# Mixture stage of a two-block transformer: a new order of every engine's steps, and values as the weights of the probability products

### What does this kernel compute?

```python
scores = x @ w_router
_, idx = jax.lax.top_k(scores, CAP)            # CAP = 128 of 1024 tokens
x_sel = jnp.take_along_axis(x, idx[:, :, None], axis=1)
h = rmsnorm(x_sel, g1)
q, k, v = ...                                   # 16 heads of 16
att = jax.nn.softmax(jnp.where(mask, -jnp.inf, q k^T / sqrt(16)))
o = jnp.einsum('bhqk,bhkd->bqhd', att, v)
x_attn = o @ W_out.T
h2 = rmsnorm(x_sel + x_attn, g2)
x_ff = jax.nn.silu(h2 @ W1.T) * (h2 @ W2.T) @ W3.T
out = x.at[jnp.arange(Bq)[:, None], idx].set(x_sel + x_attn + x_ff)
x = x + _layernorm(out)
```

### What does the change do?

The product of the probabilities with the values changes sides. Before, a head's probabilities (128 x 128) were the weights and its values with a column of ones (17 columns) were moved past them. After, the values and 16 columns of ones (32 columns) are the weights and the probabilities are moved; four heads lie side by side in partitions of one bank. The result is transposed against before, so ScalarE copies the bank to `ob` and four TensorE transposes (the new step `ob`) turn it back, before VectorE divides by the sums. All places of the steps are new, the attention tail's moments are a step of their own (`a_mom`), and the buffer for the late scores lies in one that is used later.

```diff
@@ tail_gpsimd
-    if kind == "a_norm":
+    if kind == "a_mom":
+        g.wait_ge(e["a_stat"], b + 1)
+        rstd_and_shift(nc, w["tstats"], w["trstd"][:, :], w["tshift"][:, :], w, w["tmom"],
+                       e["tail_step"], 2 * MOMENT_STEPS * b).then_inc(e["a_rstd"], 1)
+    elif kind == "a_norm":
         if j == 0:
-            g.wait_ge(e["a_stat"], b + 1)
-            rstd_and_shift(nc, w["tstats"], w["trstd"][:, :], w["tshift"][:, :], w, w["tmom"],
-                           e["tail_step"], 2 * MOMENT_STEPS * b).then_inc(e["a_rstd"], 1)
             g.wait_ge(e["xr_in"], 16 * (b + 1))
@@ places of the steps
-    ("hnt",): (105.5, 103.5), ("q_t",): (110, 111), ("k_t",): (112, 113), ("s", 0): (114.5, 115),
-    ("s", 1): (116, 117), ("val",): (116, 115), ("pt", 0): (125, 127.5), ("pt", 1): (125.5, 126.5),
-    ("o",): (133, 134.5), ("ot",): (136, 134.5), ("xa",): (138.5, 138.5), ("hnt2",): (148, 147.5),
...
+    ("hnt",): (256, 250.5), ("q_t",): (261.5, 255), ("k_t",): (264, 261), ("s", 0): (267, 262.5),
+    ("s", 1): (268, 267), ("val",): (269, 261.5), ("pt", 0): (277, 274), ("pt", 1): (280, 277.5),
+    ("o",): (286.5, 278), ("ob",): (288, 284.5), ("ot",): (289, 279), ("xa",): (290.5, 293), ("hnt2",): (300.5, 295),
...
 RANKS_AT = (
-    124.5, 128.5, 133.5, 137.5, 141.5, 145.5, 150.5, 154.5, 158.5, 162.5, 166.5, 170.5, 174.5, 179.5, 184, 188.5,
+    281, 282.5, 289.5, 291.5, 294, 295.5, 299.5, 302, 310, 314, 318.5, 322.5, 331.5, 333.5, 335.5, 336,
 )
-TOK_AT = (191, 188.5)
+TOK_AT = (342, 339)
...
-    ("gpsimd", "keep"): (128.5,), ("gpsimd", "x2"): (133, 133, 133, 133, 149, 149, 149, 149),
...
+    ("gpsimd", "keep"): (283,), ("gpsimd", "x2"): (292, 292, 340.5, 340.5, 358, 358, 408.5, 408.5),
+    ("sync", "store"): (484,),
@@ vector
-            nc.vector.memset(val[:, :, :, D:D + 1], 1.0)
+            nc.vector.memset(val[:, :, :, D:2 * D], 1.0)
-                elif kind == "o":
+                elif kind == "ob":
...
-                    of_heads = src[:, 0:H * (D + 1)].rearrange("p (h d) -> p h d", d=D + 1)
+                    of_heads = src.rearrange("p (h d) -> p h d", d=2 * D)
@@ tensor
                     for h in range(H):
-                        last = nc.tensor.matmul(into[:, h * (D + 1):(h + 1) * (D + 1)], pt[:, h, :], val[:, r, h, :],
-                                                start=True, stop=True)
+                        at0 = 2 * D * (h % 4)
+                        last = nc.tensor.matmul(into[at0:at0 + 2 * D, h // 4 * P:(h // 4 + 1) * P], val[:, r, h, :],
+                                                pt[:, h, :], start=True, stop=True, skip_group_check=True)
+                elif kind == "ob":
+                    until_taken(pe, "o", b)
+                    for n in range(H // 4):
+                        last = nc.tensor.transpose(into[:, n * P:(n + 1) * P], ob[:, n * P:(n + 1) * P], w["ident"][:, :])
                 elif kind == "ot":
-                    until_taken(pe, "o", b)
+                    until_taken(pe, "ob", b)
@@ scalar
+                elif kind == "o":
+                    act.wait_ge(filled, uses + 1)
+                    if b:
+                        until_filled(act, "ob", b - 1)
+                    nc.scalar.copy(ob[:, :], src).then_inc(taken, 1)
```

More of the change, by code:

```diff
@@ L454, in attention_steps @@
             continue
+        put(behind + 21, ("a_mom", b))
         for t in range(4):
@@ L588 @@
     xn2_ready x2_ready stored""".split()
-TAIL_STEPS = ("a_norm", "x1_stat", "x1_rstd", "keep", "xn1", "score", "x2", "store_x1", "store")
+TAIL_STEPS = ("a_mom", "a_norm", "x1_stat", "x1_rstd", "keep", "xn1", "score", "x2", "store_x1", "store")
 def tail_sync(nc, sp, io, w, e, kind, b):
@@ L1199 @@
 PAIR_STEPS = ("s", "pt", "gate", "up", "xt", "q", "qt", "ms", "flip")
-SINGLE_STEPS = ("hnt", "k_t", "q_t", "val", "o", "ot", "xa", "hnt2", "ff", "xst", "ks", "tok", "flat")
+SINGLE_STEPS = ("hnt", "k_t", "q_t", "val", "o", "ob", "ot", "xa", "hnt2", "ff", "xst", "ks", "tok", "flat")
 ROUND_BEHIND = ("ks", "q")
@@ L1207 @@
 PRODUCTS_AT = {
-    ("hnt",): (105.5, 103.5), ("q_t",): (110, 111), ("k_t",): (112, 113), ("s", 0): (114.5, 115),
[7 rows of a table removed]
+    ("hnt",): (256, 250.5), ("q_t",): (261.5, 255), ("k_t",): (264, 261), ("s", 0): (267, 262.5),
[7 rows of a table added]
 }
 OTHERS_AT = {
-    ("l1",): 93, ("xs",): 96, ("hn",): 98, ("pick",): 107.5, ("r1",): 111, ("exp", 0): 115.5, ("exp", 1): 117,
-    ("less", 0): 117, ("less", 1): 118, ("hn2",): 144.5, ("r2",): 155, ("x2",): 165, ("xn2",): 168.5, ("r3",): 177,
-    ("r4",): 181.5, ("put",): 189, ("samp",): 191.5, ("load",): 207.5, ("store_q",): 210.5,
+    ("l1",): 242, ("xs",): 249.5, ("hn",): 251, ("pick",): 255, ("r1",): 263, ("exp", 0): 264.5, ("less", 0): 266,
+    ("exp", 1): 269.5, ("less", 1): 270.5, ("hn2",): 295, ("r2",): 311.5, ("x2",): 317.5, ("xn2",): 319.5,
+    ("r3",): 327.5, ("r4",): 332, ("put",): 336, ("samp",): 342.5, ("load",): 404, ("store_q",): 438,
 }
 RANKS_AT = (
-    124.5, 128.5, 133.5, 137.5, 141.5, 145.5, 150.5, 154.5, 158.5, 162.5, 166.5, 170.5, 174.5, 179.5, 184, 188.5,
+    281, 282.5, 289.5, 291.5, 294, 295.5, 299.5, 302, 310, 314, 318.5, 322.5, 331.5, 333.5, 335.5, 336,
 )
-TOK_AT = (191, 188.5)
+TOK_AT = (342, 339)
 TAIL_AT = {
-    ("gpsimd", "a_norm"): (110.5, 112, 112, 112, 112, 112, 112, 112), ("gpsimd", "x1_rstd"): (128,),
-    ("gpsimd", "keep"): (128.5,), ("gpsimd", "x2"): (133, 133, 133, 133, 149, 149, 149, 149),
-    ("scalar", "a_norm"): (100,) * NT, ("scalar", "xn1"): (116,) * NT,
-    ("vector", "x1_stat"): (99,) * NT, ("vector", "score"): (118.5,) * NT,
-    ("sync", "store_x1"): (100,), ("sync", "store"): (150,),
+    ("scalar", "a_norm"): (0, 0, 0, 0, 238.5, 238.5, 238.5, 238.5), ("sync", "store_x1"): (223,),
+    ("gpsimd", "a_mom"): (256,), ("scalar", "xn1"): (256.5, 256.5, 256.5, 256.5, 261.5, 261.5, 261.5, 261.5),
+    ("vector", "x1_stat"): (257.5, 257.5, 257.5, 257.5, 260, 260, 260, 260),
+    ("gpsimd", "a_norm"): (266.5, 266.5, 266.5, 266.5, 273.5, 273.5, 273.5, 273.5),
+    ("vector", "score"): (269.5, 269.5, 269.5, 269.5, 273, 273, 273, 273), ("gpsimd", "x1_rstd"): (278.5,),
+    ("gpsimd", "keep"): (283,), ("gpsimd", "x2"): (292, 292, 340.5, 340.5, 358, 358, 408.5, 408.5),
+    ("sync", "store"): (484,),
 }
-FLAT_AT = (126, 118)
+FLAT_AT = (278, 272.5)
 def integer_weights(io, w):
@@ L1308, in mod_loop @@
             "hnt": m.sb("hnt", [P, 2, KC, P]), "qt": m.sb("cqt", [P, 2, KC, P]), "kbd": m.sb("kbd", [P, KC, HC, P]),
-            "val": m.sb("cval", [P, 2, H, D + 1]), "sm": m.sb("sm", [P, H, P]), "smx": m.sb("smx", [P, 2, H]),
+            "val": m.sb("cval", [P, 2, H, 2 * D]), "ob": m.sb("cob", [P, BANK]), "sm": m.sb("sm", [P, H, P]), "smx": m.sb("smx", [P, 2, H]),
             "pt": m.sb("cpt", [P, H, P]), "rs": m.sb("crs", [P, 2, H]), "o": m.sb("co", [P, 2, C]),
@@ L1319, in mod_loop @@
             "qtt": m.sb("qtt", [P, KC, T]),
-            "s8": m.sb("cs8", [LATE_B, T]), "top": m.sb("ctop", [LATE_B, CAP]), "idx": m.sb("cidx", [LATE_B, CAP], U32),
+            "s8": w["ms1"][0:LATE_B, :], "top": m.sb("ctop", [LATE_B, CAP]), "idx": m.sb("cidx", [LATE_B, CAP], U32),
             "idxf": m.sb("cidxf", [LATE_B, CAP]), "tokf": m.sb("ctokf", [P, LATE_B]),
@@ L1343, in mod_all @@
     single_number = {step: k for k, step in enumerate(s for s in products if s[0] in SINGLE_STEPS)}
-    (xg, xs, hn, hnt, qt, kbd, val, sm, smx, pt, rs, o, ot, xa, junk, ss, hn2, hnt2, gate, xp, x2s, xn2s, stats, mv, var,
-     scale, xn, sx, xst, ksbd, xnt, q, qtt) = (mem[n] for n in """xg xs hn hnt qt kbd val sm smx pt rs o ot xa junk ss
+    (xg, xs, hn, hnt, qt, kbd, val, sm, smx, pt, rs, o, ob, ot, xa, junk, ss, hn2, hnt2, gate, xp, x2s, xn2s, stats, mv, var,
+     scale, xn, sx, xst, ksbd, xnt, q, qtt) = (mem[n] for n in """xg xs hn hnt qt kbd val sm smx pt rs o ob ot xa junk ss
         hn2 hnt2 gate xp x2s xn2s stats mv var scale xn sx xst ksbd xnt q qtt""".split())
```

### What did one profiled run look like?

How to read it: one execution, slowest core, us unless ns; L and a number is a source line. 1 busy time by engine, 2 the same in 40 slices (tenths; PEclk the granted TensorE clock), 3 DMA queues, 4 the chain that set the end, 5 groups by cost and what they waited for, 6 DMA issues and landing times. The chain is left out here.

```text
span 2778.3 us, 40505 instructions
## 1 busy us (share of the span) xinstructions
PE 2515.5 (91%) x14196; PEld 1494.4 (54%) x14196; DVE 1739.7 (63%) x4778; ACT 1180.4 (42%) x1885; POOL 895.5 (32%) x1420
## 2 busy tenths in 40 slices
PE   5999999999999999999857999976999999999997
PEld 2444444454444444444436888843666666666664
DVE  6767576676868678778759664736544444454452
ACT  2556666656566665566623332121232223222311
POOL 4040523507153260621251221114324415325241
PEclk8899999999999999999967999988999999999999
DMA  5252350514326062331220222321102102011010
GB/s 172 63 161 56 114 147 25 183 56 160 102 76 185 25 184 56 131 115 53 76 90 24 73 94 89 115 92 62 47 17 76 62 16 76 18 61 47 24 38 31
DMA packets 150140, 228.65 MB, mean 82 GB/s; under 512 B 18757, under 2 KB 114961, under 8 KB 141650
## 3 DMA queue, kind: packets, MB, share of 16 engines
q1 hardware_dynamic: 145842, 222.04, 25.6%
q0 software_dynamic: 4096, 4.01, 0.5%
HBM read 113.75 MB, written 112.27 MB: 81 GB/s over the span
## 5 line engine op out<-in xcount | busy, mean ns | idle before, releaser
L1137 ACT ACTIVATE pt<-ps 128x1024 f32<-128x1024 f32 (+3 forms) x768 | 600.3, 811 | 306.4 <-PE ps L1033 211.3
L931 DVE CUSTOM_DVE_ANT_0 masked<-ps,mask_q 128x128 bf16<-128x128 f32 (+3 forms) x1024 | 473.1, 485 | 183.4 <-PE ps L1009 181.3
L1009 PE MATMUL ps<-sk,sq 96*128 96x512 bf16 (+3 forms) x1536 | 429.5, 337 | 57.7 <-DVE mx L931 16.7
L935 DVE TENSOR_REDUCE mx<-ps 128x1 f32<-128x512 f32 x512 | 351.6, 687 | 93.4 <-PE ps L1009 92.9
L1030 PE MATMUL ps<-sq,sk 99*128 99x512 bf16 (+3 forms) x1536 | 399.0, 329 | 12.0 <-DMA sq<-scratch_nm_parts 10.2
L1009 PEld LDWEIGHTS ps<-sk,sq 96*128 96x128 bf16 x1536 | 132.2, 97 | 376.4 <-DVE mx L931 98.9
L1049 PE MATMUL ps<-pt,val 128*32 128x512 f32 (+3 forms) x3072 | 328.5, 500 | 3.0 <-ACT yt L1145 3.0
L1030 PEld LDWEIGHTS ps<-sq,sk 99*128 99x128 bf16 x1536 | 147.5, 98 | 157.1 <-ACT pt L1137 55.1
L2414 PE MATMUL ps<-w_fc,eyb 128*128 128x256 f32 x1024 | 227.3, 380 | 2.3 <-ACT eyb L2468 2.3
L2402 PE MATMUL ps<-w_xr,w_fc 128*128 128x512 f32 x512 | 224.3, 596 | 1.5 <-ACT w_xr L2458 1.5
L2468 ACT ACTIVATE eyb<-ps,w_fc_b 128x512 f32<-128x512 f32 x128 | 88.0, 687 | 304.4 <-PE ps L2402 296.6
(11 more groups left out here) (343 smaller groups left out, 4339.2 us busy)
## 6 DMA issues: line engine op xcount, KB each, us to landing
scratch_stacks<-space SPq DMA_DIRECT2D x32, 768.0 KB, 4.2
sq<-scratch_stacks SPq DMA_DIRECT2D x32, 768.0 KB, 8.7
sk<-scratch_stacks SPq DMA_DIRECT2D x32, 768.0 KB, 9.5
scratch_stacks<-space SPq DMA_DIRECT2D x32, 512.0 KB, 5.0
scratch_x<-w_xr SPq DMA_DIRECT2D x16, 1024.0 KB, 7.8
space<-in_L_attn_x SPq DMA_DIRECT2D x8, 1024.0 KB, 14.0
scratch_stacks<-space SPq DMA_DIRECT2D x32, 256.0 KB, 6.1
w_xr<-in_L_attn_x SPq DMA_DIRECT2D x8, 1024.0 KB, 6.3
```

Source lines behind the costliest of these rows:

```text
L931: nc.vector.tensor_tensor_reduce(mem["masked"][:, slot, 0:n], ps[:, RING[slot], 0:n], mem["mask_q"][:, BANK - n:BANK], 1.0, -3e38, ALU.add ...
L935: nc.vector.reduce_max(mx[:, hh, i, half:half + 1], ps[:, RING[slot], 0:n], AX.X)\
L1009: nc.tensor.matmul(ps[:, bank, 0:n], sq[0:ROWS, h, i * P:(i + 1) * P], sk[0:ROWS, h, half * BANK:half * BANK + n], start=True, stop=True)\
L1137: nc.scalar.activation(pt[:, u % 3, 2 * pair:2 * pair + 2, 0:n], ps[:, bank:bank + 2, 0:n], ACT.Exp, scale=SCALE).then_inc(e["exp_done"], 1)
```

### How long did it take before?

| what | before |
|---|---|
| median of 3 runs | 2781.16 us (2778.76 to 2781.85) |
| profiled execution | 2780.3 us, span 2778.3 us |
| TensorE (PE) busy | 2515.5 us, 91% of the span |
| VectorE (DVE) busy | 1739.7 us, 63% |
| ScalarE (ACT) busy | 1180.4 us, 42% |
| GpSimd (POOL) busy | 895.5 us, 32% |

### What was predicted before the run?

TensorE was taken to bound the mixture stage from 1550 us, VectorE to be fuller around 1450. At least 5 us from the late batches' product and 4 to 10 from the order, together 15 us, gave 2766 us, range 2746 to 2785.

### Did it help?

New time over old: 0.9893, so faster.

The changed kernel takes 2751.46 us (2749.82 to 2752.91, 3 runs) where the kernel before took 2781.16: a ratio of new to old time of 0.9893, 95% interval 0.988 to 0.9906. That is 29.7 us less, about twice the 15 us of the forecast, inside its range of 2746 to 2785 us.

A forecast was written before the change was run, and what follows sets the result against it.

The forecast's parts named there:

- the late batches run on a full TensorE: Mixture stage from 1550 us: TensorE busy 25.00 of 25.00 us, so time falls only by TensorE work that goes away.
- What a batch saves on TensorE: Product in the mixture stage: about 1 us saved per batch, 8 us over eight, at least 5 from the late five.
- the granted clock of 0.93 to 1.00: TensorE in the mixture stage from 1550 us: busy without a gap at this clock; no gain from it was forecast.
- the heads side by side: New product on TensorE: 32-column loads, 128 moving columns, four heads side by side, 0.05 to 0.1 us each, 0.8 to 1.6 per batch.
- The order's share: New order of steps in the mixture stage: 4 to 10 us from filling VectorE's wait and moving GpSimd tail steps.
- the first rank behind the second probability copy: VectorE in the mixture stage: fills part of its 7.61 us wait for the scores; within the order's 4 to 10 us.
- GpSimd's steps out of the way of the scales: GpSimd in the mixture stage: eight tail steps moved out of the scales' way; within the order's 4 to 10 us.
- The way to the other side: Longer chain from product to output and a worse order open 3 us gaps per batch on TensorE: 2790 us; slower 0.16.

### Why it is faster, and why the prediction was right in kind and short in size

**The main cause.** The mixture stage has two halves with different limits, and the change helps each with a different part. Ahead of `tok`, the step that gives the last three batches their tokens, the chain of score, rank and token lookup on VectorE sets the time; there the new order of the steps takes 13.0 us off (156.6 to 143.6 us). Behind `tok` TensorE is busy almost without a gap; there the turned product takes most of 15.5 us off (265.0 to 249.5 us): 11.1 us as work of its own, and the next largest part because products behind it no longer run at half clock (the gate and up products took 36.8 us before and 30.7 after). Run alone, the new order with the old product gave a ratio of 0.9939, the new product in the old order 0.9966, both together 0.9893 and, run again, 0.9898.

**That the late batches run on a full TensorE, and that less of its work is less time there: right.** With the new order kept and only the old product put back, that half took 263.2 us in place of 249.5, and TensorE's busy time in it 257.5 in place of 243.7: 13.8 us of work, 13.7 us of time. Of this work 10.3 us are the product's own.

**What a batch saves on TensorE: the step that was mis-sized.** The prediction took about 1 us per batch and at least 5 us in all. It is 4.2 - 1.1 - 0.6 = 2.5 us per batch over the whole stage, and 11.1 us for the five batches behind `tok` (19.5 us before, 8.4 after). The removed product was sized at 2.0 to 3.3 us and is 4.2 us, since its rows were counted as one product each where every f32 product has two. The new product was sized at 0.8 to 1.6 us and is 1.1 us, partly by luck, since the attention product's rows that it was sized from were counted in the same way; the transposes were taken at 0.6 us and are 0.6 us.

**The clock: a term that the prediction did not have.** It took the granted clock of 0.93 to 1.00 behind `tok` as given, and the clock rose with the change, from 0.97 to 0.99. Behind `tok` it stood at one half for 13.6 us before, each time from an old product on, and for 6.8 us after, in a wait near the end. The turned product alone, in the old order, brought this to nothing, and the gate and up products behind it fell from 36.8 to 31.6 us. In the new order the queries' product, which comes next there, took 59.2 us beside the old product and 54.8 beside the new.

**That the heads side by side make the new product cheap: right.** With only the issue order altered, so that four products in a row go to the same 32 partitions, its busy time rose from 8.7 to 19.7 us. The half behind `tok` grew by 6.8 us in the trace and the timed median by only 2 to 4 us.

**The order's share: forecast at 4 to 10 us, measured at 13.0 us, and partly for another reason.** The prediction named the first rank behind the second probability copy, which fills VectorE's wait for the scores. With that move alone undone the kernel took the same time (0.9904 against 0.9898). What counted was the wait ahead of the scores: on GpSimd the keep factors stood before the scale of batch 1, and VectorE's list put that batch's centring before the work that leads to the scores. Put back in the changed kernel, these few places cost 8 to 10 us (0.9935 against 0.9898), with a wait of 6.22 us on VectorE and the first rank 8.9 us later. Brought into the kernel before, they moved `tok` 6.5 us ahead, but gave 4.1 us back behind it (0.9981), where the clock then fell at more of the old products. GpSimd's steps out of the way of the scales, which the prediction named second, were a part of this.

**The way to the other side, a longer chain that opens gaps of 3 us per batch: real, but not in this order.** With the new product in the old order TensorE waited for ScalarE's copy five times 1.7 us behind `tok` and stood idle 14.4 us in all, so of 15 us less work 6.6 us came out as time. In the new order it never waits for that copy behind `tok`. Slower than the kernel before was only a mixed order, the new tail among the old batches' places (1.0023), and there the cause was another: one store held the last batch 22.25 us.

**What stays open.** Beyond the head, the order takes another few microseconds off the ranking stretch (108.7 us with the head alone in the old places, 104.9 in the new). No run took that apart. Why the clock fell at some of the old products and not at others is open too. Mixing half of the new places with half of the old gave 0.9988, 1.0023 and, with its store mended, 0.9962, so it belongs to no one group of steps.

### What carries over to other kernels?

Split a stage at the step where its limit changes, and price each part of a change on the side where it acts: TensorE work was worth its full time behind `tok` and hardly anything ahead of it. On engines that walk one list, look for the first wait on the way to the step that everything later hangs on; here one scale queued behind work that nobody awaited yet cost 8 to 10 us. When a product is replaced, compare the products behind it too: the same rows took 6.55 us behind the old product and 3.72 behind the new, by the clock. When a product has few output rows, turning it so that several fit side by side can pay for extra copies and transposes, but only where the order hides the hand-over to the engine that copies.

### What did the runs show of the hardware?

- An f32 product is two rows of the trace: 256 rows for 128 products on both sides of the change, and 32 rows for 32 transposes. A count of rows is not a count of products.
- Products with 32-column weights into different 32-partition slices overlap in f32: 8.7 us for 128 of them issued slice by slice in turn, 19.7 us when four in a row share a slice, with each load at 109 ns in both.
- TensorE's granted clock fell to one half while the profile showed it busy without a gap. It did so during or right behind 17-column products with 128-column weights, in three of the five batches of one kernel and five of five of another; with the turned product in their place it fell, in the same stretch, only around waits of TensorE.
- The attention stage, the same in all of these kernels, ended at different times from execution to execution: its last output began on VectorE between 1393.3 and 1400.6 us. Differences of a few microseconds are better read from the stage's own start than from the whole span.
